# Attention: the order of waits in front of an instruction

## The chip, the cores and the metric

The kernel runs on one core of a Trainium2 chip. The metric is the device time of one execution in microseconds; the median of several executions counts. Engines run side by side and are held together by semaphores that count up: TensorE (PE, matmuls; its weight loads are PEld), VectorE (DVE), ScalarE (ACT), GpSimd (POOL) and SyncE (SP, which issues the DMAs).

## The reference

Two layers follow each other. The change lies in the attention of the second, for 2 sequences of 2048 positions, 16 heads of 32:

```python
qh, kh, vh = heads(q), heads(k), heads(v)
scores = einsum('bqhd,bkhd->bhqk', qh, kh) / sqrt(hd)
scores = scores + transpose(rel_table[_rel_bucket(n)], (2, 0, 1))[None]
attn = softmax(scores, axis=-1)
ctxv = einsum('bhqk,bkhd->bqhd', attn, vh).reshape(Bb, n, hid)
```

The position bias is constant outside a band of three blocks of 128 around the diagonal.

## The kernel before

The program runs six stages one after the other (`prepare`, `first_layer`, `project_qkv`, `attention`, `project_context`, `mlp`), each a block in which every engine has its own hand-written instruction stream. The order within an engine is the order of the code; there is no scheduler. Only `attention` is touched.

`attention` works through 16 pairs of heads (n = 0 to 15; PAIRS). A pair has 64 steps t (STEP): four quarters of 512 queries, and in each 16 blocks of 128 keys; each step does both heads, a = 0 and 1. Work of two kinds is interleaved:

- *The pass of pair n.* `scores` (line 1115) multiplies 128 keys by 512 queries into one of three PSUM banks. In the steps near the diagonal (`segment(t)`: steps 0 to 4, 19 to 24, 39 to 44 and 59 to 63) VectorE adds the band to the bank (`add_band`, line 1252). ScalarE takes the exponential (line 1194) into a ring of eight steps in SBUF. TensorE multiplies two steps of the ring with the values (`product`, line 1125, two steps later), GpSimd adds two steps of the ring (line 1293), and TensorE sums two such additions over the keys (`total`, line 1135). At the end of a quarter ScalarE copies the finished products and sums out (`take_products`, line 1178, and `take_sums`, line 1183), two and three steps into the next quarter.
- *The maxima of the next pair, n + 1 or n + 2.* `unit` on TensorE (line 1109) multiplies 128 queries by 512 keys into one of three other banks. VectorE reduces each bank to a maximum: a plain reduce (line 1231), or, where the bank meets the band, a custom reduce that adds the band as it goes (line 1227). There are two units a step.

TensorE's stream in a step is score, unit, score, unit; an odd step ends in a product, every fourth in a total. A score needs the exponential three before it in order, since the banks are three; so the second score of an odd step t waits for the first exponential of step t - 1.

The semaphores of the change: `st_mm` (scores done), `band_added`, `exp_done`, `av_mm` and `sum_mm` (products and totals done), `added` (GpSimd), `av_taken` and `sum_taken` (copies done), `cx_out` and `sx_out` (copies stored by DMA), `unit_mm` and `unit_max` (a unit done, its reduce done). `E0`, `A0`, `Q0`, `U0` are head starts that let the first waits of a ring pass.

Of the kernel before, what the change touches and what calls it, by code (L numbers as in the profile page):

```python
# [943 lines left out]
def attention(nc, g):  # L944
# [7 lines left out]
    with ctx:  # L952
# [150 lines left out]
        def _(pe):  # L1103
# [13 lines left out]

            def product(n, u, d):
                qc, kd = d // QD, d % QD
                pe.wait_ge(exp_done, n * (2 * STEP) + (4 * d + 4 + E0) + START)  # L1120
                if kd == 0:
                    pe.wait_ge(av_taken, n * NQC + qc + START)
                for i in range(4):
                    t, a = 2 * d + i // 2, i % 2
                    mm = pe.matmul(av[HD * i:HD * i + HD, :], v[:, u, t % QB, HD * a:HD * a + HD],  # L1125
                                   pe_ring[:, t % RING, a, :], start=kd == 0, stop=kd == QD - 1)
                mm.then_inc(av_mm, 1)

            def total(n, f):
                qc, kf = f // QQ, f % QQ  # L1130
                pe.wait_ge(added, n * DUOS + (2 * f + 2 + A0) + START)
                if kf == 0:
                    pe.wait_ge(sum_taken, n * NQC + qc + START)
                for i in range(4):
                    mm = pe.matmul(sums[HD * i:HD * i + HD, :], ones[:, :], pp[:, (2 * f + i // 2) % ADDED, i % 2, :],  # L1135
                                   start=kf == 0, stop=kf == QQ - 1)
                mm.then_inc(sum_mm, 1)
# [35 lines left out]
        @block.scalar  # L1173
        def _(act):
            def take_products(n, qc):
                act.wait_ge(av_mm, n * DUOS + ((qc + 1) * QD + A0) + START)
                act.wait_ge(cx_out[qc % 2], n * (32 * (NQC // 2)) + 32 * (qc // 2) + START)
                act.activation(cx[:, qc % 2, :], av, ACT.Copy).then_inc(av_taken, 1)  # L1178

            def take_sums(n, qc):  # L1180
                act.wait_ge(sum_mm, n * QUADS + ((qc + 1) * QQ + Q0) + START)
                act.wait_ge(sx_out[qc % 2], n * (64 * (NQC // 2)) + 64 * (qc // 2) + START)
                act.activation(sx[:, qc % 2, :], sums, ACT.Copy).then_inc(sum_taken, 1)

            def pair(n, u):
                for t in range(STEP):
                    for a in range(2):
                        act.wait_ge(st_mm, n * (2 * STEP) + (2 * t + a + 1) + START)
                        if segment(t):
                            act.wait_ge(band_added, n * n_adds + (ADDS[t] + a + 1) + START)  # L1190
                        if a == 0 and t % 2 == 0:
                            act.wait_ge(av_mm, n * DUOS + ((t - RING) // 2 + 1 + A0) + START)
                            act.wait_ge(added, n * DUOS + ((t - RING) // 2 + 1 + A0) + START)
                        act.activation(pe_ring[:, t % RING, a, :], st(u, t, a), ACT.Exp).then_inc(exp_done, 1)  # L1194
                    begun = not isinstance(n, int) or n > 0
                    if t == 2 and begun:
                        take_products(n - 1, NQC - 1)
                    if t == 3 and begun:
                        take_sums(n - 1, NQC - 1)
                    if t in TAKE_AT:  # L1200
                        take_products(n, TAKE_AT[t])
                    if t - 1 in TAKE_AT:
                        take_sums(n, TAKE_AT[t - 1])
# [12 lines left out]
        def _(dve):  # L1216
            def unit(n, u, e):
                a, qt, kc = e // (QB * NCH), e // NCH % QB, e % NCH
                out = mx[:, QB * a + qt, kc:kc + 1]
                if e == 0:  # L1220
                    dve.wait_ge(nm_done, n + START)
                dve.wait_ge(unit_mm, n * UNITS + (e + 1) + START)
                if 4 * kc <= qt + 1 and 4 * kc + 3 >= qt - 1:
                    at = PAD + kc * CH - (qt - 1) * P
                    dve.wait_ge(unit_max, n * UNITS + (e - 1 + U0) + START)
                    dve.sem_inc(held, 1)
                    dve.tensor_tensor_reduce(out=trash[:, e % 2, :], in0=s1(u, e), in1=wide[:, u, a, at:at + CH],  # L1227
                                             scale=1.0, scalar=-3.0e38, op0=ALU.add, op1=ALU.max,
                                             accum_out=out).then_inc(unit_max, 1)
                else:  # L1230
                    dve.tensor_reduce(out, s1(u, e), AX.X, ALU.max).then_inc(unit_max, 1)  # L1231

            def maxima(n):
# [53 lines left out]
        def _(pool):  # L1287
            def pair(n):
                for d in range(DUOS):
                    pool.wait_ge(exp_done, n * (2 * STEP) + (4 * d + 4 + E0) + START)  # L1290
                    if d % 2 == 0:
                        pool.wait_ge(sum_mm, n * QUADS + ((d - ADDED) // 2 + 1 + Q0) + START)
                    pool.tensor_tensor(pp[:, d % ADDED, :, :], pe_ring[:, 2 * d % RING, :, :],  # L1293
                                       pe_ring[:, (2 * d + 1) % RING, :, :], ALU.add).then_inc(added, 1)

# [661 lines left out]
```

## Time and profile before

| | us |
|---|---|
| median of 3 runs (4117.5 to 4122.4) | 4120.7 |
| the profiled execution, its own time | 4120.7 |
| span of that execution, first to last instruction | 4118.9 |
| TensorE busy | 3733.3 (91%) |
| VectorE busy | 2366.2 (57%) |
| GpSimd busy | 1978.2 (48%) |
| ScalarE busy | 1540.5 (37%) |

Busy shares over the whole span mix six stages. Attention fills roughly the stretch from 1200 to 3160 us, and its rows are to be read by pair and step: in a timeline, the start of a row plus its length is the end of the instruction (for matmuls a modelled end), and the bracket tells how long the engine had been idle and who ended that. The name in brackets is inferred; where two events fall together it can be the wrong one of the two.

### The profile page before, as it was taken

The page shows a single profiled execution, that of the slowest core. Times are in us where ns is not written, and L with a number is a line of the kernel's source. Part 1 is how long each engine was busy: PE and PEld are TensorE (multiplying, and loading weights), DVE is VectorE, ACT ScalarE, POOL GpSimd, SP SyncE. Part 2 cuts the span into 40 slices and gives each one's busy share as a digit, 9 for nine tenths or more (in the row PEclk, how much of TensorE's full clock was granted, in tenths as well). Part 3 has the DMA queues.
Part 4 walks back from the last instruction along what each step waited for, and adds up shares of the span by engine and source line. Part 5 has one row for each costly group of instructions (what it writes and reads, how often), then busy time and mean ns, then how long its engine had stood idle before and what let it go on. Part 6 is the DMA issues. An engine that isn't in the chain of part 4 may idle for free. (4 is left out here: it accounts for less than half of the span.)

```text
span 4118.9 us, 62117 instructions
## 1 busy us (share of the span) xinstructions
PE 3733.3 (91%) x17724; PEld 2220.5 (54%) x17724; DVE 2366.2 (57%) x4632; ACT 1540.5 (37%) x2628; POOL 1978.2 (48%) x977
## 2 busy tenths in 40 slices
PE   6889999499699999999999999999996659999998
PEld 3677777377444444444434444444432448888887
DVE  3344534344498787777777777778851852222222
ACT  2111111122016565555656555656665111111111
POOL 1343443343216666565656666666665543333333
PEclk8899999799769999999999999999998889999999
DMA  6432231445620222211222212222001951000000
GB/s 228 130 113 70 70 108 46 147 169 196 181 61 12 58 58 61 58 39 28 60 58 58 61 23 45 60 58 58 12 9 58 317 179 42 31 31 31 31 31 31
DMA packets 178959, 320.84 MB, mean 78 GB/s; under 512 B 53795, under 2 KB 70339, under 8 KB 168775
## 3 DMA queue, kind: packets, MB, share of 16 engines
q1 hardware_dynamic: 170437, 311.39, 26.3%
q10 hardware_dynamic: 8256, 6.29, 0.6%
q8 instruction: 119, 1.95, 0.2%
q14 instruction: 147, 1.20, 0.1%
HBM read 219.44 MB, written 103.95 MB: 79 GB/s over the span
## 5 line engine op out<-in xcount | busy, mean ns | idle before, releaser
L1293 POOL TENSOR_TENSOR probs<-probs 128x1024 f32<-128x1024 f32 x512 | 1221.0, 2385 | 868.2 <-ACT probs L1194 868.2
L1194 ACT ACTIVATE probs<-ps 128x512 f32<-128x512 f32 x2048 | 1127.0, 598 | 768.6 <-PE ps L1115 473.2
L1231 DVE TENSOR_REDUCE mx<-ps 128x1 f32<-128x512 f32 x1344 | 886.4, 685 | 183.2 <-PE ps L1109 183.2
L1115 PE MATMUL ps<-q,k 128*128 128x512 f32 x2048 | 898.4, 444 | 39.1 <-ACT probs L1194 29.9
L1109 PE MATMUL ps<-k,q 126*128 126x512 f32 x2048 | 847.3, 427 | 52.2 <-DMA v<-v_d 32.0
L1115 PEld LDWEIGHTS ps<-q,k 128*128 128x128 f32 x2048 | 382.2, 188 | 811.3 <-ACT probs L1194 688.1
L1227 DVE CUSTOM_DVE_ANT_0 trash<-ps,wide 128x512 f32<-128x512 f32 x704 | 475.1, 687 | 157.5 <-PE ps L1109 130.1
L1125 PE MATMUL ps<-probs,v 128*32 128x512 f32 x4096 | 548.9, 608 | 7.3 <-ACT cx L1178 6.8
L1109 PEld LDWEIGHTS ps<-k,q 126*128 126x128 f32 x2048 | 403.8, 197 | 150.4 <-DVE mx L1227 47.6
L1801 POOL TENSOR_TENSOR u_lo<-u,u_hi 128x512 fp32r<-128x512 f32 x128 | 176.0, 1377 | 447.9 <-DVE u_hi L1751 447.9
L1252 DVE TENSOR_TENSOR ps<-ps,wt 128x256 f32<-128x256 f32 (+2 forms) x704 | 306.4, 439 | 138.3 <-PE ps L1115 136.8
L1751 DVE CAST u_hi<-u 128x512 fp32r<-128x512 f32 x128 | 55.7, 440 | 510.0 <-ACT u L1696 510.0
L1696 ACT ACTIVATE u<-ps,b 128x512 f32<-128x512 f32 x128 | 88.4, 690 | 530.4 <-PE ps L59 514.6
L1135 PE MATMUL ps<-probs,ones 128*32 128x512 f32 x2048 | 272.7, 605 | 1.4 <-POOL probs L1293 1.4
L57 PE MATMUL ps<-h_hi,w_hi 128*128 128x512 f32 x512 | 201.3, 393 | 5.4 <-POOL h_lo L1796 4.9
L57 PE MATMUL ps<-w_hi,u_hi 128*128 128x512 f32 x512 | 200.7, 392 | 2.9 <-POOL u_lo L1801 2.9
L59 PE MATMUL ps<-h_hi,w_lo 128*128 128x512 f32 x512 | 200.2, 391 | 0.0
L58 PE MATMUL ps<-h_lo,w_hi 128*128 128x512 f32 x512 | 200.2, 391 | 0.0
L59 PE MATMUL ps<-w_hi,u_lo 128*128 128x512 f32 x512 | 199.3, 389 | 0.0
L58 PE MATMUL ps<-w_lo,u_hi 128*128 128x512 f32 x512 | 199.2, 389 | 0.0
L654 POOL TENSOR_TENSOR a_lo<-attn,a_hi 128x512 fp32r<-128x512 f32 x64 | 82.3, 1291 | 225.1 <-ACT a_hi L548 225.0
L1125 PEld LDWEIGHTS ps<-probs,v 128*32 128x32 f32 x4096 | 80.8, 108 | 189.6 <-issue 100.4
(213 smaller groups left out, 4817.8 us busy)
## 6 DMA issues: line engine op xcount, KB each, us to landing
rb<-ratio_d SPq DMA_DIRECT2D x128, 128.0 KB, 4.4
q<-q_hi_d SPq DMA_DIRECT2D x32, 512.0 KB, 8.2
k<-k_hi_d SPq DMA_DIRECT2D x32, 512.0 KB, 10.7
ctx_t_d<-cx SPq DMA_DIRECT2D x128, 128.0 KB, 2.3
x<-x_d SPq DMA_DIRECT2D x16, 1024.0 KB, 5.6
xk<-in_x_t SPq DMA_DIRECT2D x8, 1024.0 KB, 11.4
xt<-in_x_chunks SPq DMA_DIRECT2D x8, 1024.0 KB, 7.9
y<-in_x_tiles SPq DMA_DIRECT2D x8, 1024.0 KB, 5.5
```

Of the source, the lines that this page charges most:

```text
L57: pe.matmul(out, w_hi, x_hi, start=start, stop=False)
L58: pe.matmul(out, w_hi, x_lo, start=False, stop=False)
L59: return pe.matmul(out, w_lo, x_hi, start=False, stop=stop)
L1109: pe.matmul(s1(u, e), q[0:MROW, u, a, qt * P:(qt + 1) * P], k[0:MROW, u, a, kc * CH:(kc + 1) * CH], start=True, stop=True).then_inc(unit_m ...
L1115: pe.matmul(st(u, t, a), k[:, u, a, kt * P:(kt + 1) * P], q[:, u, a, qc * CH:(qc + 1) * CH], start=True, stop=True).then_inc(st_mm, 1)
L1125: mm = pe.matmul(av[HD * i:HD * i + HD, :], v[:, u, t % QB, HD * a:HD * a + HD], pe_ring[:, t % RING, a, :], start=kd == 0, stop=kd == QD - 1)
L1135: mm = pe.matmul(sums[HD * i:HD * i + HD, :], ones[:, :], pp[:, (2 * f + i // 2) % ADDED, i % 2, :], start=kf == 0, stop=kf == QQ - 1)
L1194: act.activation(pe_ring[:, t % RING, a, :], st(u, t, a), ACT.Exp).then_inc(exp_done, 1)
L1227: dve.tensor_tensor_reduce(out=trash[:, e % 2, :], in0=s1(u, e), in1=wide[:, u, a, at:at + CH], scale=1.0, scalar=-3.0e38, op0=ALU.add, op ...
L1231: dve.tensor_reduce(out, s1(u, e), AX.X, ALU.max).then_inc(unit_max, 1)
L1252: dve.tensor_tensor(bank, bank, wt[:, u, a, (lo - kt + 1) * P:(hi - kt + 2) * P], ALU.add).then_inc(band_added, 1)
L1293: pool.tensor_tensor(pp[:, d % ADDED, :, :], pe_ring[:, 2 * d % RING, :, :], pe_ring[:, (2 * d + 1) % RING, :, :], ALU.add).then_inc(added, 1)
```

## The change

In five places the waits ahead of an instruction change places, and in a sixth one is left out:

- `product` and `total` on TensorE, at the first of a quarter: the wait for the copy that frees the bank comes first, the wait for the exponentials or the additions last.
- `take_products` and `take_sums` on ScalarE: the wait for the DMA comes first, the wait for TensorE last.
- ScalarE's exponentials, first of an even step: the waits that free the ring (`av_mm`, `added`) come first. Last comes the wait for the band where there is one, and for the score where there is none; the wait for the score is dropped where the band is waited for, since VectorE adds the band after the score.
- VectorE's custom reduces: the wait for the older reduce comes first, the wait for the unit last, on the semaphore instruction that stands ahead of the reduce.
- GpSimd's additions: the wait for the totals comes first, the wait for the exponentials last.

```diff
             def product(n, u, d):
                 qc, kd = d // QD, d % QD
-                pe.wait_ge(exp_done, n * (2 * STEP) + (4 * d + 4 + E0) + START)
                 if kd == 0:
                     pe.wait_ge(av_taken, n * NQC + qc + START)
+                pe.wait_ge(exp_done, n * (2 * STEP) + (4 * d + 4 + E0) + START)
...
             def total(n, f):
                 qc, kf = f // QQ, f % QQ
-                pe.wait_ge(added, n * DUOS + (2 * f + 2 + A0) + START)
                 if kf == 0:
                     pe.wait_ge(sum_taken, n * NQC + qc + START)
+                pe.wait_ge(added, n * DUOS + (2 * f + 2 + A0) + START)
...
             def take_products(n, qc):
+                act.wait_ge(cx_out[qc % 2], n * (32 * (NQC // 2)) + 32 * (qc // 2) + START)
                 act.wait_ge(av_mm, n * DUOS + ((qc + 1) * QD + A0) + START)
-                act.wait_ge(cx_out[qc % 2], n * (32 * (NQC // 2)) + 32 * (qc // 2) + START)
...
             def pair(n, u):
                 for t in range(STEP):
                     for a in range(2):
-                        act.wait_ge(st_mm, n * (2 * STEP) + (2 * t + a + 1) + START)
-                        if segment(t):
-                            act.wait_ge(band_added, n * n_adds + (ADDS[t] + a + 1) + START)
                         if a == 0 and t % 2 == 0:
                             act.wait_ge(av_mm, n * DUOS + ((t - RING) // 2 + 1 + A0) + START)
                             act.wait_ge(added, n * DUOS + ((t - RING) // 2 + 1 + A0) + START)
+                        if segment(t):
+                            act.wait_ge(band_added, n * n_adds + (ADDS[t] + a + 1) + START)
+                        else:
+                            act.wait_ge(st_mm, n * (2 * STEP) + (2 * t + a + 1) + START)
...
-                dve.wait_ge(unit_mm, n * UNITS + (e + 1) + START)
                 if 4 * kc <= qt + 1 and 4 * kc + 3 >= qt - 1:
                     at = PAD + kc * CH - (qt - 1) * P
                     dve.wait_ge(unit_max, n * UNITS + (e - 1 + U0) + START)
+                    dve.wait_ge(unit_mm, n * UNITS + (e + 1) + START)
                     dve.sem_inc(held, 1)
...
                 else:
+                    dve.wait_ge(unit_mm, n * UNITS + (e + 1) + START)
                     dve.tensor_reduce(out, s1(u, e), AX.X, ALU.max).then_inc(unit_max, 1)
...
                 for d in range(DUOS):
-                    pool.wait_ge(exp_done, n * (2 * STEP) + (4 * d + 4 + E0) + START)
                     if d % 2 == 0:
                         pool.wait_ge(sum_mm, n * QUADS + ((d - ADDED) // 2 + 1 + Q0) + START)
+                    pool.wait_ge(exp_done, n * (2 * STEP) + (4 * d + 4 + E0) + START)
```

`take_sums` changes as `take_products` does. Three places of the instruction streams, in the loops, show it.
ScalarE, first and second exponential of an even step with band; before:

```order
L1188 ISA
L1190 ISA [waits stage_in2]
L1192 ISA [waits ada_in0]
L1193 ISA [waits bias_mm]
L1194 ACTIVATE probs<-ps 128x512 [waits bias_copied]
L1188 ISA
L1190 ISA [waits stage_in2]
L1194 ACTIVATE probs<-ps 128x512 [waits ada_in0]
```

And now:

```order
L1189 ISA
L1190 ISA [waits bias_mm]
L1192 ISA [waits bias_copied]
L1195 ACTIVATE probs<-ps 128x512 [waits ada_in0]
L1192 ISA
L1195 ACTIVATE probs<-ps 128x512 [waits ada_in0]
```

The band wait moved from the third row, with two more operations behind it, to the exponential itself; one register operation fell away at each exponential.

TensorE, end of step 3 in a loop pair: the second unit, the first product of a quarter and the next score; before:

```order
L1109 MATMUL ps<-k,q 128x512 [waits x_in1]
L1120 ISA
L1122 ISA [waits ada_in1]
L1125 MATMUL ps<-probs,v 32x512 [waits step_mm]
L1125 MATMUL ps<-probs,v 32x512 x3
L1114 ISA
L1115 MATMUL ps<-q,k 128x512 [waits ada_in1]
```

And now:

```order
L1109 MATMUL ps<-k,q 128x512 [waits x_in1]
L1121 ISA
L1122 ISA [waits step_mm]
L1125 MATMUL ps<-probs,v 32x512 [waits ada_in1]
L1125 MATMUL ps<-probs,v 32x512 x3
L1114 ISA
L1115 MATMUL ps<-q,k 128x512 [waits ada_in1]
```

The wait for the copy moved from the product to the register operation ahead of it, and the wait for the exponentials the other way.

VectorE, a custom reduce in a loop pair, between two band additions; before:

```order
L1252 TENSOR_TENSOR ps<-ps,wt 128x256 [waits stage_in2]
L1222 ISA
L1225 ISA [waits x_in0]
L1227 ISA trash,mx<-ps,wide 128x512 [waits x_in1]
L1227 ISA mx 128x1
```

And now:

```order
L1254 TENSOR_TENSOR ps<-ps,wt 128x256 [waits stage_in2]
L1225 ISA
L1226 ISA [waits x_in1]
L1228 ISA trash,mx<-ps,wide 128x512 [waits x_in0]
L1228 ISA mx 128x1
```

The wait for the unit moved from the register operation to the semaphore instruction that stands directly ahead of the reduce.

## Rows read from the trace of the kernel before

**Rows 1.** Stretches: width, busy us (x instructions) of each engine, granted clock, DMA.

```profile
1700.00:1800.00 100.00, 97.24 (x511) 41.76 (x512) 76.88 (x173) 59.59 (x111) 62.03 (x26) 0.98 0.28 60
...
1864.66:1872.94 8.28, 8.11 (x44) 3.49 (x43) 8.28 (x19) 4.90 (x9) 4.57 (x3) 1.00 0.06 15
...
2200.00:2300.00 100.00, 98.05 (x523) 41.55 (x522) 79.52 (x180) 61.90 (x114) 63.15 (x27) 1.00 0.27 59
```

**Rows 2.** Timeline, pair 4 without band: start, length, engine, line, idle before.

```profile
1721.64 0.50 PE L1115 MATMUL ps<-q,k 128*128 128x512 f32 x1
...
1722.38 1.08 ACT L1194 ACTIVATE probs<-ps 128x512 f32<-128x512 f32 x2 [1.00 <-PE ps L1115]
...
1723.76 0.51 PE L1115 MATMUL ps<-q,k 128*128 128x512 f32 x1
...
1724.31 1.09 ACT L1194 ACTIVATE probs<-ps 128x512 f32<-128x512 f32 x2 [0.84 <-PE ps L1115]
```

**Rows 3.** Timeline, pair 5 (loop), end of step 24 and step 25.

```profile
1872.65 0.29 DVE L1252 TENSOR_TENSOR ps<-ps,wt 128x128 f32<-128x128 f32 x1
...
1872.94 0.40 PE L1115 MATMUL ps<-q,k 128*128 128x512 f32 x1
...
1873.17 0.39 PE L1109 MATMUL ps<-k,q 126*128 126x512 f32 x1
...
1873.18 1.31 ACT L1194 ACTIVATE probs<-ps 128x512 f32<-128x512 f32 x2 [0.41 <-DVE ps L1252]
...
1873.83 0.50 PE L1115 MATMUL ps<-q,k 128*128 128x512 f32 x1 [0.27 <-ACT probs L1194]
```

**Rows 4.** Timeline, pair 13 (unrolled), the same place.

```profile
2868.80 0.29 DVE L1252 TENSOR_TENSOR ps<-ps,wt 128x128 f32<-128x128 f32 x1
...
2869.18 0.60 ACT L1194 ACTIVATE probs<-ps 128x512 f32<-128x512 f32 x1 [0.20 <-DVE ps L1252]
...
2869.83 0.50 PE L1115 MATMUL ps<-q,k 128*128 128x512 f32 x1
```

**Rows 5.** Timeline, pair 5, steps 2 to 5.

```profile
1832.87 0.59 ACT L1178 ACTIVATE cx<-ps 128x512 f32<-128x512 f32 x1
...
1833.51 1.07 PE L1125 MATMUL ps<-probs,v 128*32 128x512 f32 x8 [0.62 <-ACT cx L1178]
...
1835.05 0.30 DVE L1252 TENSOR_TENSOR ps<-ps,wt 128x128 f32<-128x128 f32 x1 [0.25 <-PE ps L1115]
...
1835.58 1.72 ACT L1194 ACTIVATE probs<-ps 128x512 f32<-128x512 f32 x3 [0.24 <-PE ps L1115]
...
1836.22 0.50 PE L1115 MATMUL ps<-q,k 128*128 128x512 f32 x1
```

**Rows 6.** Timeline, pair 4, steps 18 and 19.

```profile
1738.02 0.60 ACT L1178 ACTIVATE cx<-ps 128x512 f32<-128x512 f32 x1
...
1739.24 0.39 PE L1109 MATMUL ps<-k,q 126*128 126x512 f32 x1
...
1739.56 0.64 PE L1125 MATMUL ps<-probs,v 128*32 128x512 f32 x4
```

**Rows 7.** Timeline, pair 5 (loop), steps 28 and 29.

```profile
1880.09 0.39 PE L1109 MATMUL ps<-k,q 126*128 126x512 f32 x1
...
1880.80 0.69 DVE L1227 CUSTOM_DVE_ANT_0 trash<-ps,wide 128x512 f32<-128x512 f32 x1 [1.12 <-PE ps L1109]
...
1881.97 0.64 PE L1125 MATMUL ps<-probs,v 128*32 128x512 f32 x4
```

**Rows 8.** Timeline, pair 13 (unrolled), steps 28 and 29.

```profile
2876.10 0.40 PE L1109 MATMUL ps<-k,q 126*128 126x512 f32 x1
...
2876.72 0.69 DVE L1227 CUSTOM_DVE_ANT_0 trash<-ps,wide 128x512 f32<-128x512 f32 x1 [1.02 <-PE ps L1109]
...
2877.90 0.64 PE L1125 MATMUL ps<-probs,v 128*32 128x512 f32 x4
```

**Rows 9.** Costliest groups: busy, mean ns of one, idle before and its releaser.

```profile
L1135 PE MATMUL ps<-probs,ones 128*32 128x512 f32 x2048 | 272.7, 605 | 1.4 <-POOL probs L1293 1.4
```

More of the change, by code:

```diff
@@ L1175, in take_products @@
             def take_products(n, qc):
+                act.wait_ge(cx_out[qc % 2], n * (32 * (NQC // 2)) + 32 * (qc // 2) + START)
                 act.wait_ge(av_mm, n * DUOS + ((qc + 1) * QD + A0) + START)
-                act.wait_ge(cx_out[qc % 2], n * (32 * (NQC // 2)) + 32 * (qc // 2) + START)
                 act.activation(cx[:, qc % 2, :], av, ACT.Copy).then_inc(av_taken, 1)
             def take_sums(n, qc):
+                act.wait_ge(sx_out[qc % 2], n * (64 * (NQC // 2)) + 64 * (qc // 2) + START)
                 act.wait_ge(sum_mm, n * QUADS + ((qc + 1) * QQ + Q0) + START)
-                act.wait_ge(sx_out[qc % 2], n * (64 * (NQC // 2)) + 64 * (qc // 2) + START)
                 act.activation(sx[:, qc % 2, :], sums, ACT.Copy).then_inc(sum_taken, 1)
```

## The prediction

> **What bounds the kernel now.** The change touches the attention stage alone, so the stretches of that stage were read first. In an ordinary hundred microseconds of it TensorE is busy 98% of the time at the full clock, VectorE 80%, ScalarE 62%, GpSimd 63% [rows 1]. TensorE therefore sets the end, and a wait on another engine is worth what it makes TensorE stand.
>
> Next the rows of one pair, in order of time. They show two kinds of steps. In steps without band, TensorE's stream goes on whatever ScalarE does. In rows 2 the same exponential starts once 0.24 us after the modelled end of its score matmul (1721.64 + 0.50, then 1722.38) and once 0.04 us after it (1723.76 + 0.51, then 1724.31). The first stands at an even step and its score wait is followed by two more register operations; the second has the score wait on itself. A late wait with two operations behind it thus costs 0.20 us, or 0.10 us an operation. TensorE's next matmuls do not move for it.
>
> In steps with band VectorE adds the band before the exponential and has its own reduces to do. In the stretch from step 20 to step 24 it is busy 8.28 of 8.28 us [rows 1], so here VectorE sets the pace and TensorE waits for the exponential. The stretch ends in a chain that can be read row by row [rows 3]: band done at 1872.65 + 0.29 = 1872.94, exponential at 1873.18 (0.24 later), second score of step 25 at 1873.83, TensorE having had nothing to run (0.27 us idle). That is where a shorter wait reaches the end.
>
> **The change part by part.** The loop bodies hold pairs 1 to 12 of TensorE and ScalarE and pairs 0 to 11 of VectorE; in the unrolled pairs thresholds are constants.
>
> *ScalarE, even steps in the loop.* Before, two register operations stand between the score or band wait and the exponential; after, none. The exponential starts 0.20 us earlier. In steps without band this is 21 exponentials a pair worth nothing, since TensorE's stream covers them [rows 2]; if that cover were gone each would cost its 0.20 us. In steps with band it counts only where VectorE's saturated stretch ends, because inside it TensorE's head start only leads to VectorE's next band. Those ends are steps 25, 45 and 5. At step 25 the score could start 0.23 us after the unit at 1873.17, at 1873.40; it now starts at 1873.83, so the whole 0.20 us fits [rows 3]. The unrolled pair 13 shows that the gain arrives: there the exponential starts 0.09 us after the band (2868.80 + 0.29, then 2869.18) and the score 0.74 us after it, against 0.89 us in pair 5 [rows 3, 4]: 0.15 us less latency, 0.15 us earlier on TensorE. Step 45 is built alike. Two places in twelve pairs: 24 x 0.20 = 4.8 us.
>
> *TensorE, first product of a quarter.* The words of the change do not hold here. At step 3 the copy of the previous sums (1832.87 + 0.59 = 1833.46) is what the product waits for, and it starts 0.05 us after it, 0.62 us idle before [rows 5]. The change moves this wait to the register operation and puts the older exponential wait on the product. One operation then stands behind the late wait. No row shows this on TensorE: it costs between 0 (the operation runs under the wait) and 0.20 us (two operations on ScalarE); I take ScalarE's price of one, 0.10 us. Behind it on TensorE's queue are the product and the scores of step 4, whose band VectorE waits for (0.25 us idle at 1835.05) [rows 5], so the 0.10 us is on the path. The exponential that follows, 0.23 us after the band (1835.35, then 1835.58), gains 0.20 us, and the second score of step 5 comes 0.10 us earlier in sum: 12 x 0.10 = 1.2 us. At the other three quarters the copy is done long before (1738.02 + 0.60, product at 1739.56) [rows 6] and the edit costs nothing; without that 0.94 us of cover it would be 0.10 us each.
>
> [...]
>
> *VectorE, reduces with band.* The wait for the unit matmul moves from a register operation to the semaphore instruction behind it. Now the reduce starts 0.32 us after its unit (1880.09 + 0.39, then 1880.80); in pair 13, where one semaphore instruction holds both waits, 0.22 us (2876.10 + 0.40, then 2876.72) [rows 7, 8]. TensorE feels it at steps 29 and 33, where its fourth unit waits for that bank: from the first unit to the product 1.88 us against 1.80 us in pair 13. One of the two instructions in between goes; that is worth between 0.08 (pair 13) and 0.16 us (half of 0.32). I take 0.12: 24 places in pairs 0 to 11, 2.9 us.
>
> *The rest costs nothing.* The dropped score wait takes a register operation off 44 exponentials a pair; those whose band wait stood last already had it on themselves, and the operation ran under the exponential before. The copies' product and sum waits are long satisfied when ScalarE comes to them. GpSimd's additions start earlier at every second one, but TensorE stands only 1.4 us in the whole run for them [rows 9]. In the unrolled pairs the builder keeps the first wait written on the instruction, so there the order turns round: even exponentials without band go from 0.04 to about 0.09 us, hidden as in rows 2, and the others win some hundredths inside VectorE's stretch. I put zero, with half a microsecond either way.
>
> Sum: 4.8 + 1.2 + 2.9 = 8.9 us. The profiled execution took 4120.7 us (span 4118.9), which is the median of the three runs, so the forecast is 4120.7 - 8.9 = **4111.8 us**.
>
> **The rivals.** *VectorE takes it back.* After step 24 VectorE still owes reduces; if TensorE's earlier scores only meet full unit banks, the 4.8 us of steps 25 and 45 vanish and 1.2 + 2.9 = 4.1 us stay: 4116.6 us. For it: VectorE busy 8.28 of 8.28 us [rows 1]. Against it: in pair 13 VectorE had the same work and the score did come 0.15 us earlier [rows 4].
>
> *Every blocked score gains.* Scores wait in the same way at steps 1, 21, 41 and 61. If VectorE were not the pace there, four more places of 0.20 us in twelve pairs would add 9.6 us: 4102.2 us. The saturated row speaks against it.
>
> *TensorE loses its run-ahead (slower).* If a held register operation stopped TensorE's queue at all 48 first products of the loop, and not at step 3 alone, at VectorE's 0.32 us, the largest price of a late wait in these rows, the loss is 48 x 0.32 = 15.4 us in place of the 1.2 us counted: 4126.1 us. It turns the sum into a loss from about 0.21 us each ((8.9 + 1.2) / 48), and passes 0.2% above 0.38 us each. Against it: a register operation with a wait stands at these products already, and where it is satisfied the product follows the unit in 0.32 us (1739.24, then 1739.56) [rows 6].
>
> *It does nothing.* If the builder arranged the loop's waits as in the unrolled pairs, nothing would change: 4120.7 us. The listing of the instructions speaks against it.
>
> **How the numbers follow.** A measurement of this kernel can tell about 0.2%, 8.2 us, from no change, so the line runs at 4112.5 us, close to the forecast. Chances: the forecast 62% (0.48 below the line, 0.14 above it, since each term may be off by a fifth); VectorE takes it back 18%, within the line; every blocked score 8%, faster; nothing 5%; run-ahead lost 7% (0.03 within, 0.04 slower). Faster 0.48 + 0.08 = 0.56; same 0.14 + 0.18 + 0.05 + 0.03 = 0.40; slower 0.04. The clock adds a spread: a hundred microseconds with a short drop show 0.98 granted [rows 1], up to 2 us each, and such drops may come or go. The range goes from 4106 (sum and two drops less, 4111.8 - 4, and some of the extra places) to 4118 (VectorE's rival with one drop more).
>
> **What would show it right or wrong.** Right: in loop pairs the even exponentials start about 0.04 us after score or band; the score of step 25 comes 0.20 us sooner after its band, 0.69 in place of 0.89 us; the reduce of step 28 starts 0.20 us after its unit; the product of step 3 starts about 0.15 us after the copy. Wrong: step 25 keeps its 0.89 us, or the units behind it wait by as much; the products of step 19 move away from 0.32 us behind their unit; or the stretch between steps 20 and 24 itself gets shorter, which VectorE's saturation excludes.

## The result and the profile after

The changed kernel takes 4107.9 us (median, 4102.1 to 4112.4) against 4118.7 us (4112.8 to 4125.3) for the kernel before in the same series: 10.8 us less in the medians, a ratio of 0.9968 (0.9958 to 0.9979). The forecast was a gain of 8.9 us, to 4111.8 us.

In the two profiled executions attention, from its first score to its last, takes 1944.6 us against 1956.6 us, 12.1 us less; the spans differ by more (4100.3 against 4118.9 us), because the untouched stages ahead of attention took 6.9 us less in the second one. So the comparison below is made inside attention.

The costliest groups (busy, mean ns of one, idle before and who ended it), before:

```profile
L1194 ACT ACTIVATE probs<-ps 128x512 f32<-128x512 f32 x2048 | 1127.0, 598 | 768.6 <-PE ps L1115 473.2
...
L1115 PE MATMUL ps<-q,k 128*128 128x512 f32 x2048 | 898.4, 444 | 39.1 <-ACT probs L1194 29.9
...
L1227 DVE CUSTOM_DVE_ANT_0 trash<-ps,wide 128x512 f32<-128x512 f32 x704 | 475.1, 687 | 157.5 <-PE ps L1109 130.1
L1125 PE MATMUL ps<-probs,v 128*32 128x512 f32 x4096 | 548.9, 608 | 7.3 <-ACT cx L1178 6.8
```

And after:

```profile
L1195 ACT ACTIVATE probs<-ps 128x512 f32<-128x512 f32 x2048 | 1127.5, 599 | 755.9 <-PE ps L1115 449.2
...
L1115 PE MATMUL ps<-q,k 128*128 128x512 f32 x2048 | 901.1, 446 | 26.5 <-ACT probs L1195 16.1
...
L1125 PE MATMUL ps<-probs,v 128*32 128x512 f32 x4096 | 547.6, 607 | 8.9 <-ACT cx L1178 8.2
L1228 DVE CUSTOM_DVE_ANT_0 trash<-ps,wide 128x512 f32<-128x512 f32 x704 | 474.5, 686 | 136.8 <-PE ps L1109 128.3
```

No instruction got faster; idle time went. TensorE stands 12.6 us less ahead of its scores (39.1 to 26.5) and 1.6 us more ahead of its products (7.3 to 8.9). VectorE stands 20.7 us less ahead of its custom reduces.

The stretches that answer to [rows 1], an ordinary hundred microseconds and step 20 to 24 of pair 5 (width, busy us and instructions of each engine, granted clock, DMA):

```profile
1688.80:1788.80 100.00, 97.70 (x516) 42.45 (x520) 76.96 (x174) 60.55 (x112) 62.03 (x26) 0.98 0.28 60
1852.54:1860.82 8.28, 8.28 (x44) 3.50 (x43) 8.28 (x20) 4.89 (x9) 4.55 (x3) 1.00 0.04 10
```

VectorE is still busy 8.28 of 8.28 us between steps 20 and 24. What follows it is shorter. The timeline at the end of step 24, the place of [rows 3]:

```profile
1860.52 0.30 DVE L1254 TENSOR_TENSOR ps<-ps,wt 128x128 f32<-128x128 f32 x1
...
1860.70 0.50 PE L1115 MATMUL ps<-q,k 128*128 128x512 f32 x1
...
1860.85 0.60 ACT L1195 ACTIVATE probs<-ps 128x512 f32<-128x512 f32 x1 [0.21 <-DVE ps L1254]
...
1861.50 0.50 PE L1115 MATMUL ps<-q,k 128*128 128x512 f32 x1
```

The band is done at 1860.82, the exponential starts 0.03 us later (was 0.24), and the second score of step 25 comes 0.68 us after the band (was 0.89), TensorE no longer idle ahead of it. Steps 2 to 5, the place of [rows 5]:

```profile
1820.81 0.59 ACT L1178 ACTIVATE cx<-ps 128x512 f32<-128x512 f32 x1
...
1821.55 1.06 PE L1125 MATMUL ps<-probs,v 128*32 128x512 f32 x8 [0.77 <-ACT cx L1178]
...
1823.09 0.30 DVE L1254 TENSOR_TENSOR ps<-ps,wt 128x128 f32<-128x128 f32 x1 [0.34 <-PE ps L1115]
...
1823.42 0.60 ACT L1195 ACTIVATE probs<-ps 128x512 f32<-128x512 f32 x1
...
1824.07 0.50 PE L1115 MATMUL ps<-q,k 128*128 128x512 f32 x1
```

The product now starts 0.15 us after the copy's end at 1821.40 (was 0.05) and VectorE's wait behind it grew from 0.25 to 0.34 us; the exponential behind the next band gains (0.03 us after it, was 0.23). Steps 28 and 29, the place of [rows 7]:

```profile
1867.78 0.40 PE L1109 MATMUL ps<-k,q 126*128 126x512 f32 x1
...
1868.37 0.69 DVE L1228 CUSTOM_DVE_ANT_0 trash<-ps,wide 128x512 f32<-128x512 f32 x1 [1.00 <-PE ps L1109]
...
1869.55 0.64 PE L1125 MATMUL ps<-probs,v 128*32 128x512 f32 x4
```

The reduce starts 0.19 us after its unit (was 0.32), and from that unit's start to the product it is 1.77 us (was 1.88).

### The profile page after: what moved, and what is told of

It is laid out like the page before. It is cut to its first block and busy times, and to the rows that moved or that the text cites. A ratio compares the mean times of both kernels' runs of the same rounds, so it can differ in the third digit from the quotient of the medians.

```text
span 4100.3 us, 61413 instructions
## 1 busy us (share of the span) xinstructions
PE 3732.7 (91%) x17724; PEld 2226.0 (54%) x17724; DVE 2357.6 (57%) x4632; ACT 1540.9 (38%) x2628; POOL 1980.2 (48%) x977
## 5 line engine op out<-in xcount | busy, mean ns | idle before, releaser
L1115 PE MATMUL ps<-q,k 128*128 128x512 f32 x2048 | 901.1, 446 | 26.5 <-ACT probs L1195 16.1
L1803 POOL TENSOR_TENSOR u_lo<-u,u_hi 128x512 fp32r<-128x512 f32 x128 | 176.0, 1377 | 447.6 <-DVE u_hi L1753 447.6
L654 POOL TENSOR_TENSOR a_lo<-attn,a_hi 128x512 fp32r<-128x512 f32 x64 | 82.4, 1292 | 223.7 <-ACT a_hi L548 223.6
## 6 DMA issues: line engine op xcount, KB each, us to landing
k<-k_hi_d SPq DMA_DIRECT2D x32, 512.0 KB, 10.8
```

The lines of the kernel that those rows point to most:

```text
L1115: pe.matmul(st(u, t, a), k[:, u, a, kt * P:(kt + 1) * P], q[:, u, a, qc * CH:(qc + 1) * CH], start=True, stop=True).then_inc(st_mm, 1)
L1803: pool.tensor_tensor(u_lo[:, j % 3, :], u[:, j % 2, :], f32(u_hi[:, j % 3, :]), ALU.subtract).then_inc(u_lo_done, 1)
```

## Experiments

All kernels are compared by the same measure: the time from the first score of one step to that of another, a mean over the loop pairs (for 28–36 those of VectorE). "Turn" goes from step 59 to step 9 of the next pair, a mean over the four turns inside a loop body, in which neither TensorE nor ScalarE nor VectorE comes to the branch of its loop: those out of pairs 1, 4, 7 and 10. A turn with such a branch differs by up to 1 us between the kernel before and e8, which agree in the other columns to 0.04 us, but for pair 15. There is one trace for each kernel. "Pair 15" goes from its step 9 to the last score. All in us.

| kernel | 9–19 | 19–28 | 28–36 | 39–48 | turn | pair 15 | attention |
|---|---|---|---|---|---|---|---|
| before | 18.81 | 17.75 | 14.98 | 17.81 | 27.51 | 83.4 | 1956.6 |
| after | 18.80 | 17.58 | 14.72 | 17.58 | 27.15 | 84.4 | 1944.6 |
| e1, ScalarE alone | 18.81 | 17.57 | 14.98 | 17.57 | 27.17 | 84.4 | 1946.5 |
| e2, VectorE alone | 18.83 | 17.76 | 14.75 | 17.80 | 27.37 | 83.5 | 1954.5 |
| e3, all but the product | 18.80 | 17.57 | 14.72 | 17.58 | 27.03 | 84.4 | 1942.3 |
| e4, each wait where it is late | 18.80 | 17.59 | 14.71 | 17.57 | 27.07 | 83.2 | 1941.9 |
| e5, product alone | 18.84 | 17.76 | 14.98 | 17.81 | 27.60 | 83.5 | 1956.7 |
| e6, VectorE in the turn | 18.83 | 17.77 | 14.97 | 17.82 | 27.32 | 83.5 | 1957.7 |
| e7, two operations more | 19.36 | 17.96 | 15.05 | 17.98 | 27.90 | 83.4 | 1980.7 |
| e8, the rest | 18.81 | 17.79 | 14.96 | 17.77 | 27.51 | 83.2 | 1956.6 |
| e9, ScalarE, stretch ends | 18.82 | 17.58 | 14.97 | 17.61 | 27.31 | 83.4 | 1946.3 |
| e10, ScalarE, all others | 18.81 | 17.76 | 14.98 | 17.79 | 27.34 | 83.5 | 1954.2 |

**ScalarE alone (e1).** The kernel before with the new exponentials only:

```diff
-    act.wait_ge(st_mm, ...)
-    if segment(t):
-        act.wait_ge(band_added, ...)
     if a == 0 and t % 2 == 0:
         act.wait_ge(av_mm, ...)
         act.wait_ge(added, ...)
+    if segment(t):
+        act.wait_ge(band_added, ...)
+    else:
+        act.wait_ge(st_mm, ...)
```

> Only ScalarE's exponentials get the new order and lose the score wait; TensorE, VectorE, GpSimd and the copies wait as before. Lengths are from a step's first score to a later step's first score, in loop pairs. Theory one (ScalarE and VectorE each gave their own part): steps 19 to 28 and 39 to 48 as short as in the changed kernel (about 17.58 us, before 17.75 and 17.80), steps 28 to 36 as before (14.98), the turn from step 59 to step 9 of the next pair about 27.3 us (before 27.5, changed 27.14); 7 to 8 us less in all, about 4111. Theory two (the turn was ScalarE's alone): the turn about 27.05 us, since the product's moved wait is not paid; about 4108.

Measured: 4108.7 us, ratio 0.9982 (0.9973 to 0.9991). The stretches behind steps 24 and 44 have the changed kernel's times, 28–36 that of before. The turn gained 0.34 us, more than the 0.20 us of its one stretch end; 27.17 us lies between the two theories. Pair 15 lost 1 us.

**VectorE alone (e2).** The kernel before with the unit's wait last at the custom reduces:

```diff
-    dve.wait_ge(unit_mm, ...)
     if 4 * kc <= qt + 1 and 4 * kc + 3 >= qt - 1:
         dve.wait_ge(unit_max, ...)
+        dve.wait_ge(unit_mm, ...)
...
     else:                                # plain reduce, waits as before
+        dve.wait_ge(unit_mm, ...)
```

> Only VectorE's custom reduces get the new order. Theory one: steps 28 to 36 as in the changed kernel (14.71 us, before 14.98), steps 19 to 28 as before (17.75), and the turn from step 59 to step 9 shorter by about 0.25 us (27.25 against 27.5), because a custom reduce at step 60 and one at step 0 came late in VectorE's own chain; 6 us less in all, about 4113. Theory two: the turn stays at 27.5 us and only steps 28 to 36 gain; 3 us less, about 4116.

Measured: 4116.1 us, ratio 0.9993 (0.9984 to 1.0002). The interval holds 1, so the time of the whole kernel does not show the edit; the stretches do. Only 28–36 (0.24 us) and the turn (0.14 us) move, the turn by about half of what theory one expected.

**All but the product (e3).** The changed kernel with the product's two waits put back:

```diff
-    if kd == 0:
-        pe.wait_ge(av_taken, ...)
     pe.wait_ge(exp_done, ...)
+    if kd == 0:
+        pe.wait_ge(av_taken, ...)
```

> The changed kernel, but the first product of a quarter waits as before, for the copy on itself. Both theories: the product of step 3 starts 0.04 instead of 0.13 us after the copy, and the turn from step 59 to step 9 is 0.09 us shorter than in the changed kernel (27.05); 1.1 us less than the changed kernel, about 4107. If a held register operation on TensorE costs no more than the wait it replaces once VectorE is in front, the turn stays at 27.14 us.

Measured: 4105.0 us, ratio 0.9968 (0.9956 to 0.998). The product is back at 0.05 us behind the copy and the turn is 0.11 us shorter than in the changed kernel; in attention 2.3 us. Pair 5's step 3 in this kernel, copy and product:

```profile
1825.83 0.59 ACT L1178 ACTIVATE cx<-ps 128x512 f32<-128x512 f32 x1
...
1826.47 1.07 PE L1125 MATMUL ps<-probs,v 128*32 128x512 f32 x8 [0.69 <-ACT cx L1178]
```

**The product alone (e5).** The kernel before with only the product's waits exchanged:

```diff
-    pe.wait_ge(exp_done, ...)
     if kd == 0:
         pe.wait_ge(av_taken, ...)
+    pe.wait_ge(exp_done, ...)
```

> Only the first product of a quarter gets the new order. Expected by the prediction's step: the product of step 3 starts 0.13 us after the copy (before 0.04), the turn from step 59 to step 9 gets 0.09 us longer (27.6 us), no other stretch moves, and at steps 19, 35 and 51 the product stays where it was (0.32 us behind its unit). If TensorE lost its run-ahead, those three would move too. About 1 us more in all.

Measured: 4122.1 us in one execution. The product of step 3 waits 0.15 us behind the copy (the median of the loop pairs) and the turn is 0.09 us longer; the stretches with the other three quarters' products stay within 0.03 us:

```profile
1831.17 0.59 ACT L1178 ACTIVATE cx<-ps 128x512 f32<-128x512 f32 x1
...
1831.91 1.07 PE L1125 MATMUL ps<-probs,v 128*32 128x512 f32 x8 [0.72 <-ACT cx L1178]
```

So here one register operation behind a late wait cost TensorE 0.10 us at step 3, where nothing covers it, and nothing at steps 19, 35 and 51, where the copy is long done: their products start 0.32 to 0.33 us after the start of their unit (medians of the loop pairs), before and in e5. TensorE does not lose its run-ahead.

**Where the waits stand.** The trace has a record of every kind of instruction in the streams, with the numbers of the semaphores that it waits for or counts up. The numbers give the names of the listing: GpSimd's line 43 counts 104 to 116 up one after the other between 1.11 and 2.05 us, in the order in which `prepare` makes them (`x_in0` and `x_in1` are 104 and 105, `stage_in2` 110, `ada_in0` 111, `ada_in1` 112, `bias_mm` 113, `bias_copied` 114, `step_mm` 116). In attention the same numbers are counted up by 2048 scores (110), 704 bands (111), 2048 exponentials (112), 512 products (113), GpSimd's 512 additions (114), the 64 copies of line 1178 (116), 2048 units (104) and the 2048 reduces of them (105); in between, 110 is counted up by 32 instructions of ScalarE's line 835, from 754.8 to 1040.2 us.

In the kernel before, a register operation of ScalarE's line 1188 is recorded 1532 times from 1328.0 to 2821.4 us (12 pairs have 1536 exponentials), one of TensorE's line 1108 1536 times from 1325.6 to 2820.2 us, one of VectorE's line 1222 1536 times from 1204.4 to 2698.0 us, none of them in the pairs outside those loops; GpSimd's lines 1290 and 1292 have 496 and 256, from 1209.0 to 3158.8 us, over all 16 pairs. The first exponential of step 24, loop and unrolled pair:

| kernel, pair | ahead of the exponential: start (us), wait | exponential: start, its own wait | after the band's end, us (times not rounded) |
|---|---|---|---|
| before, 5 | register operations: 1872.44 `st_mm`, 1872.98 `band_added`, 1873.08 `av_mm` | 1873.18 `added` | 0.229 |
| after, 5 | register operations: 1860.14 `av_mm`, 1860.24 `added` | 1860.85 `band_added` | 0.034 |
| before, 13 | semaphore instructions: 2868.40 `av_mm`, 2868.46 `added` and `band_added` | 2869.18 `st_mm` | 0.083 |
| after, 13 | semaphore instruction: 2849.17 `added` and `band_added` | 2849.25 `av_mm` | 0.115 |
| e4 (below), 13 | semaphore instruction: 2853.25 `added` and `av_mm` | 2854.05 `band_added` | 0.034 |

In pair 5 the exponential itself holds the wait that is written last, in pair 13 the one that is written first. At the custom reduce of VectorE in pair 13, step 28, before, both waits (`unit_mm` and `unit_max`) stand on one semaphore instruction, at 2876.54 us, 0.18 us ahead of the reduce.

**Each wait where it is late (e4).** The changed kernel, with the product's waits as before in the loops, and in the unrolled pairs the order before for the exponentials. There the first wait written stays on the instruction (the exponential of pair 13 in the table above), so the late one has to be written first (the diff shows the exponentials only):

```diff
+    if isinstance(n, int):
+        ready()          # wait for the band or the score, written first
     if a == 0 and t % 2 == 0:
         act.wait_ge(av_mm, ...)
         act.wait_ge(added, ...)
-    if segment(t): ... else: ...
+    if not isinstance(n, int):
+        ready()
```

> The changed kernel with each late wait next to its instruction everywhere: in the loops the product of a quarter waits as before the change; in the unrolled pairs 0, 13, 14 and 15, where the first wait written stands on the instruction, ScalarE's score or band wait is written first. Expected: 1.1 us from the loops' products as in the run without the product edit, and about 1.5 us from the unrolled pairs, of which the last pair (no units, 97.35 us before, some 0.9 us longer in the changed kernel) gives most; about 4105 in all, 2 to 3 us below the changed kernel. If the unrolled pairs hide it, only the 1.1 us.

Measured: 4104.4 us, ratio 0.9969 (0.9957 to 0.998). In attention 2.7 us less than the changed kernel, nearly half of it from pair 15 (83.2 against 84.4 us), where the exponential is what TensorE waits for. Pair 15, step 12, before:

```profile
3082.23 0.96 PE L1115 MATMUL ps<-q,k 128*128 128x512 f32 x3
...
3082.76 1.09 ACT L1194 ACTIVATE probs<-ps 128x512 f32<-128x512 f32 x2 [0.57 <-PE ps L1115]
...
3083.41 0.49 PE L1115 MATMUL ps<-q,k 128*128 128x512 f32 x1 [0.22 <-ACT probs L1194]
```

And after:

```profile
3062.43 0.96 PE L1115 MATMUL ps<-q,k 128*128 128x512 f32 x3
...
3063.05 1.09 ACT L1195 ACTIVATE probs<-ps 128x512 f32<-128x512 f32 x2 [0.66 <-PE ps L1115]
...
3063.70 0.50 PE L1115 MATMUL ps<-q,k 128*128 128x512 f32 x1 [0.30 <-ACT probs L1195]
```

The exponential starts 0.62 us after the start of the row of scores instead of 0.53: before, it waits for `st_mm` itself; after, it waits for `av_mm`, and `st_mm` stands on the semaphore instruction at 3062.96 us. The fourth score follows it: there are no units in pair 15 to cover it. The times of the whole kernel do not tell e3, e4 and the changed kernel apart (their intervals overlap); the stretches do.

**VectorE in the turn alone (e6).** As e2, but only in steps 59 to 4:

```diff
-    dve.wait_ge(unit_max, ...)
+    slot = (e // PER - EARLY) % STEP
+    if slot >= 59 or slot <= 4:
+        dve.wait_ge(unit_max, ...)
+        dve.wait_ge(unit_mm, ...)
+    else:
+        dve.wait_ge(unit_mm, ...)
+        dve.wait_ge(unit_max, ...)
```

> Only those custom reduces of VectorE get the new order that run in steps 59 to 63 and 0 to 4; the others wait as before. Theory one (VectorE's own late reduces lengthened the turn): the turn from step 59 to step 9 about 27.25 us (before 27.5), steps 28 to 36 as before (14.98). Theory two (the turn is ScalarE's): the turn stays at 27.5.

Measured: one execution of 4124.7 us. 28–36 is back at the time of before, and the turn is 0.19 us shorter: VectorE's reduces matter in the turn as well, which the forecast had put at nothing. (The same reduces gave 0.14 us in e2; the 0.05 us between the two traces stay unexplained.)

**Two operations more (e7).** The kernel before, with the two ring waits of an even exponential written twice, so that four register operations stand behind the score or band wait:

```diff
-    act.wait_ge(av_mm, ...)
-    act.wait_ge(added, ...)
+    for _ in range(2):
+        act.wait_ge(av_mm, ...)
+        act.wait_ge(added, ...)
```

> The kernel before, with two waits that are long satisfied written twice at the first exponential of an even step: two more register operations stand behind the score or band wait. If each costs 0.10 us and only the ends of VectorE's stretches count, the exponential starts 0.41 us after its wait, steps 19 to 28 and 39 to 48 get 0.2 us longer, the turn from step 59 to step 9 about 0.2, and steps 9 to 19 stay at 18.80 us. If every blocked score counted, steps 19 to 28 would get 0.4 us longer.

Measured: 4136.9 us in one execution, attention 24 us longer. The exponential starts 0.41 us after its wait in place of 0.22: 0.095 us for each operation. And the cover of the steps without band gives out: 9–19 is 0.55 us longer, 0.11 us for each of its five even steps, where the expectation had it unchanged. The turn, too, grew by 0.40 us in place of the expected 0.2. Pair 4, around step 12:

```profile
1729.23 0.50 PE L1115 MATMUL ps<-q,k 128*128 128x512 f32 x1
...
1730.15 1.09 ACT L1195 ACTIVATE probs<-ps 128x512 f32<-128x512 f32 x2 [1.42 <-PE ps L1115]
...
1730.80 0.50 PE L1115 MATMUL ps<-q,k 128*128 128x512 f32 x1
```

The exponential ends its first 0.60 us at 1730.75, and the score that needs its bank starts 0.05 us later. At 0.22 us ([rows 2]) that score was not held; at 0.41 it is.

**The rest (e8).** The changes at totals, copies and GpSimd, and the dropped score waits, without the three others:

```diff
-    pe.wait_ge(added, ...)               # total
     if kf == 0:
         pe.wait_ge(sum_taken, ...)
+    pe.wait_ge(added, ...)
...
-    act.wait_ge(st_mm, ...)              # exponentials
     if segment(t):
         act.wait_ge(band_added, ...)
+    else:
+        act.wait_ge(st_mm, ...)
```

The copies and GpSimd's additions change as in the whole change.

> All the other parts of the change: totals, copies, GpSimd's additions, and the score wait dropped where a band wait stands, with the old order at the exponentials, the custom reduces and the products. Expected: every stretch as before (17.75, 17.80, 14.98, turn 27.5 us), since none of these waits is late; the time that of before within its spread.

Measured: 4121.8 us in one execution; attention as before. These edits are worth nothing, but for 0.3 us in pair 15.

**Where in the stretch ScalarE counts (e9, e10).** The turn had gained more than its parts were priced at. e9 takes ScalarE's new order at steps 4, 24 and 44 of the loop pairs only, the last even step of each of VectorE's stretches; e10 takes it at all other even steps of the loop pairs:

```diff
+    first = not isinstance(n, int) and t in (4, 24, 44)      # e10: not in
+    if first:
+        ring()           # the waits for av_mm and added
     act.wait_ge(st_mm, ...)
     if segment(t):
         act.wait_ge(band_added, ...)
-    if a == 0 and t % 2 == 0:
-        act.wait_ge(av_mm, ...)
-        act.wait_ge(added, ...)
+    if not first:
+        ring()
```

> The kernel before with ScalarE's new order (ring waits first, score or band wait last) at the even exponentials of steps 4, 24 and 44 of the loop pairs alone, the last even step of each of VectorE's stretches; all others as before. Both theories expect the two stretches after steps 24 and 44 at the changed kernel's times: steps 19 to 28 at 17.58 us (before 17.75), 39 to 48 at 17.58 (before 17.81). Theory 'only the end of a stretch counts': with nothing else taken the turn (first score of step 59 to that of step 9 of the next pair) gains as much as with all even steps, 27.17 us (before 27.51). Theory 'ScalarE also counts inside the turn': only the 0.20 us of step 4 comes, the turn is 27.31 us.

> The complement: ScalarE's new order at all even exponentials of the loop pairs except those of steps 4, 24 and 44. 'Only the end of a stretch counts': everything stays at the times of before (steps 19 to 28 17.75 us, 39 to 48 17.81, turn 27.51). 'ScalarE also counts inside the turn': steps 19 to 28 and 39 to 48 stay at the times of before, since VectorE is busy all the time there, and the turn loses 0.14 us, to 27.37. If the stretches after 24 and 44 gain too, the reading that a gain inside VectorE's stretch is swallowed falls.

Measured: 4115.9 and 4126.0 us, one execution each. Three exponentials a pair bring the gain behind steps 24 and 44 (0.175 and 0.19 us, against 0.174 and 0.223 us in the changed kernel) and 0.20 us of the turn; all the others together bring nothing behind 24 and 44, and 0.165 us in the turn. Inside the stretch the gain is swallowed: in e10 the second score of step 21 comes 3.80 us after the first of step 19, in place of 3.98, but the first band of step 24 ends 10.97 us after it, as in the kernel before (10.96). The end of step 24 in e9 (band, exponential, second score of step 25):

```profile
1868.52 0.29 DVE L1258 TENSOR_TENSOR ps<-ps,wt 128x128 f32<-128x128 f32 x1
...
1868.84 0.60 ACT L1200 ACTIVATE probs<-ps 128x512 f32<-128x512 f32 x1 [0.21 <-DVE ps L1258]
...
1869.49 0.50 PE L1115 MATMUL ps<-q,k 128*128 128x512 f32 x1
```

And in e10:

```profile
1869.03 0.29 DVE L1258 TENSOR_TENSOR ps<-ps,wt 128x128 f32<-128x128 f32 x1
...
1869.55 1.21 ACT L1200 ACTIVATE probs<-ps 128x512 f32<-128x512 f32 x2 [0.41 <-DVE ps L1258]
...
1870.20 0.50 PE L1115 MATMUL ps<-q,k 128*128 128x512 f32 x1 [0.27 <-ACT probs L1200]
```

From band to score it is 0.68 us in e9, as in the changed kernel, and 0.88 us in e10, as before.

**What is different in the turn.** The rows of VectorE in the turn from pair 10 to pair 11 tell it: the unit, the first band of the step and the custom reduce of that unit. Before, first at step 60, then at step 0:

```profile
2568.07 0.40 PE L1109 MATMUL ps<-k,q 126*128 126x512 f32 x1
...
2568.27 0.43 DVE L1252 TENSOR_TENSOR ps<-ps,wt 128x256 f32<-128x256 f32 x1 [0.42 <-PE ps L1115]
...
2568.78 0.69 DVE L1227 CUSTOM_DVE_ANT_0 trash<-ps,wide 128x512 f32<-128x512 f32 x1
...
2575.88 0.40 PE L1109 MATMUL ps<-k,q 126*128 126x512 f32 x1
...
2576.46 0.42 DVE L1252 TENSOR_TENSOR ps<-ps,wt 128x256 f32<-128x256 f32 x1
...
2576.94 0.69 DVE L1227 CUSTOM_DVE_ANT_0 trash<-ps,wide 128x512 f32<-128x512 f32 x1
```

After, band and reduce:

```profile
2550.11 0.43 DVE L1254 TENSOR_TENSOR ps<-ps,wt 128x256 f32<-128x256 f32 x1 [0.40 <-PE ps L1115]
2550.51 0.69 DVE L1228 CUSTOM_DVE_ANT_0 trash<-ps,wide 128x512 f32<-128x512 f32 x1
...
2558.19 0.42 DVE L1254 TENSOR_TENSOR ps<-ps,wt 128x256 f32<-128x256 f32 x1
2558.52 0.68 DVE L1228 CUSTOM_DVE_ANT_0 trash<-ps,wide 128x512 f32<-128x512 f32 x1
```

From the start of a band to that of the custom reduce behind it: 0.51 us at step 60 and 0.48 us at step 0 before, 0.40 and 0.33 us after. In the first two cases the reduce starts 0.08 and 0.06 us after the band has ended; in the last two it starts 0.03 and 0.09 us ahead of the band's end. The windows from the start of step 60's first band to the start of step 0's first band show how little of that a busy share tells:

```profile
2568.27:2576.46 8.19, 8.01 (x43) 3.29 (x41) 8.12 (x19) 4.67 (x8) 4.48 (x2) 1.00 0.00 1
```

and after:

```profile
2550.11:2558.19 8.08, 8.08 (x43) 3.34 (x41) 8.08 (x19) 4.66 (x8) 4.52 (x2) 1.00 0.00 1
```

VectorE was busy 8.12 of 8.19 us, 99%, and the same 19 instructions fit in 8.08. From the end of the first band of a step to the end of its second, a mean of the turns out of pairs 4, 7 and 10, in us:

| kernel | step 60 | step 0 |
|---|---|---|
| before | 1.117 | 1.115 |
| e9, ScalarE at stretch ends | 1.115 | 1.101 |
| e10, ScalarE at all others | 1.117 | 0.941 |
| e2, VectorE alone | 1.012 | 1.055 |
| e5, product alone | 1.120 | 1.102 |
| e6, VectorE in the turn | 1.010 | 1.050 |
| e7, two operations more | 1.121 | 1.299 |
| after | 1.011 | 0.942 |

Step 60 is VectorE's: its reduce has to wait for a unit that has just ended (2568.07 + 0.40 = 2568.47, reduce 0.31 us later, now 0.20). Step 0 is mostly ScalarE's: its earlier exponentials let TensorE's first unit of step 0 come sooner, so that it ends 0.18 us ahead of the step's first band before (2576.28, then 2576.46) and 0.37 us ahead of it in e10 (2571.90, then 2572.27):

```profile
2571.50 0.40 PE L1109 MATMUL ps<-k,q 126*128 126x512 f32 x1
...
2572.27 0.42 DVE L1258 TENSOR_TENSOR ps<-ps,wt 128x256 f32<-128x256 f32 x1
...
2572.61 0.68 DVE L1233 CUSTOM_DVE_ANT_0 trash<-ps,wide 128x512 f32<-128x512 f32 x1
```

The head start begins at the exponential of step 60: the second score of step 61, 4.00 us after the first of step 59 before and TensorE idle for 0.18 us ahead of it, comes after 3.80 us in e10, and the 0.19 us are still there at the first score of step 0 (turn out of pair 10). The bands in between do not use them; the reduce of step 0 does.

Why the reduce of step 0 is late at all is told by the trace's records of VectorE's register and semaphore instructions, which the timeline leaves out. Before, the register operation that waits for the unit ran at 2576.33, 0.04 us after the unit's end at 2576.28, the semaphore instruction at 2576.80 and the reduce 0.15 us behind that. The step from the register operation to the semaphore instruction takes 0.47 to 0.49 us at step 0 in the kernels before, e2, e10 and after, and 0.12 us at step 60; what fills it no run shows. From the unit's end to the semaphore instruction it is 0.51 to 0.53 us before and in e10, where the register operation is held by the wait for the unit, and 0.40 to 0.42 us in e2 and after, where it is not. So the hold makes about 0.1 us of the delay; taken away alone (e2) it gives 0.06 of the 0.17 us, and a unit that ends 0.2 us sooner (e10) gives all of the 0.17 us with the hold still there. Two operations more on ScalarE (e7) lengthen step 0 by 0.18 us, which with some 0.2 us at step 4 makes the 0.40 us of its turn.

The sum for one turn: step 60 gives 0.106, step 0 0.173, ScalarE at step 4 0.20 (e9), the product takes 0.095 (e5): 0.38 us, against 0.36 us measured. The six turns with a branch gained more, 3.2 us together. Added up, these six turns take between 173.6 and 176.0 us in the five kernels with the new order at step 4 (e1, e3, e4, e9, after) and between 176.9 and 180.1 us in before, e2, e5, e6, e8 and e10; why the branch adds to the gain was not tested.

## Why the prediction was right and where it was wrong

- **ScalarE at steps 25 and 45** (4.8 us): right in place, mechanism and size. 12 x (0.174 + 0.223) = 4.8 us, all but some 0.03 us a pair from the exponentials of steps 24 and 44 (e9), none from those inside the stretch (e10). The rivals "VectorE takes it back" and "it does nothing" fall with it.
- **VectorE at steps 29 and 33** (2.9 us): right, with a size that was the middle of an estimate from 0.08 to 0.16 us. 12 x 0.266 = 3.2 us, nearly all of it from VectorE's edit alone (0.24 us a pair in e2).
- **The product of step 3** (0.10 us each): right, though no row had shown the price on TensorE and ScalarE's was taken for it: 0.097 us (in the median 0.148 in place of 0.051 us behind the copy), on the path, and free at the other three quarters (e3, e5). The rival "TensorE loses its run-ahead" falls (its 4126.1 us adds up to 4126.0): the 0.32 us it put on each first product was seen at none of them, step 3 took 0.10 us more and the products of steps 19, 35 and 51 stayed at 0.32 to 0.33 us behind the start of their unit.
- **The turn** (1.2 us): this is the term that was mis-sized, and the step that failed. In each turn inside a loop body 0.36 us went in place of 0.10 us, 12 x 0.36 = 4.3 us; all twelve turns together lost 5.1 us in this pair of traces, the difference coming from the turns with a branch. Its two counted parts, 0.20 at step 4 and 0.10 at the product, were right; what failed is the step "inside it TensorE's head start only leads to VectorE's next band", together with the sum for VectorE that counted steps 29 and 33 alone. Both took the saturation read at steps 20 to 24 [rows 1] for all stretches with band. It holds in the stretches from step 19 and from step 39 and not in the turn, where VectorE's reduces at steps 60 and 0 came late behind their own waits: 0.106 and 0.173 us that the forecast had put at nothing. The rival "every blocked score gains" was right at one of its four places: the earlier second score of step 61 reaches the reduce of step 0 (0.165 us a turn in e10); steps 21 and 41 gained nothing, and step 1 nothing beyond it.
- **The rest, zero**: right for totals, copies, GpSimd and the dropped waits (e8). Wrong for the unrolled pair 15, where the turned-round order costs 1 us: "hidden as in rows 2" was read in a pair that has units beside its scores, and pair 15 has none. The half microsecond allowed for the rest was too little.

Together: 4.8 + 3.2 + 5.1 - 1.0 = 12.1 us, the 12.1 us of the attention stage in the two traces (these are parts of the same two traces, so the sum shows that little else moved, not that each cause is right). The two misses, 3.9 us too little for the turns and 1.0 us too little cost in pair 15, partly cancel. In the medians of the runs it is 10.8 us; the ratio of 0.9968 makes it 13.2 us, with an interval of 8.6 to 17.3 us, which holds the 8.9 us of the forecast too.

## What to carry to other kernels

Look, engine by engine, at what stands behind the wait that is satisfied last: here every register operation there cost 0.095 to 0.098 us (TensorE in e5, ScalarE in e1 and e7), but only where no other work covered it, so a handful of places can carry most of the gain of a rewrite (here three exponentials a pair out of 32: 10.3 of the 12.1 us in attention, in one trace each). Do not carry a saturation from one stretch to the next: the same code at two other steps had 0.11 and 0.17 us to give at a busy share of 99%. And see which wait really ends up on the instruction in loops and in unrolled code, since the same source order can be right in one and wrong in the other (step 24's exponential starts 0.034 us after its band in pair 5 of the changed kernel and 0.115 us after it in pair 13; before it was 0.229 and 0.083 us).

## What was not expected of the hardware

- The price is the same on two engines and adds up: 0.097 us for one operation on TensorE (0.051 to 0.148), 0.098 us each on ScalarE for the two taken away (218 to 23 ns from the semaphore to the start of the exponential, e1) and 0.095 us each for the two added (218 to 407 ns, e7).
- At step 0 a gap of 0.07 us on VectorE (mean of the three turns) was worth 0.17 us: the reduce that is ready in time starts 0.09 us ahead of the end of the band before it (after), and the one that comes late starts 0.06 us behind it (before), without this overlap.
- VectorE takes 0.47 to 0.49 us from the register operation to the semaphore instruction behind it at step 0, and 0.12 us at step 60, in the kernels before, e2, e10 and after; the cause is open.
- The cover of TensorE's stream over a late exponential in steps without band ends between 0.22 us (before) and 0.41 us (e7).
